# A graph network's middle stage: statistics instructions, centred weights, and normalised rows made by GpSimd

**Profiler page.** One profiled execution on the slowest core, in us unless ns is written; L12 is line 12 of the kernel. 1 busy time (PEld: TensorE's weight loads), 2 busy tenths in 40 slices (PEclk: granted clock), 3 DMA queues, 4 the chain that ended last, 5 costly groups with the idle time before them and its releaser, 6 DMA issues.

```text
span 1860.0 us, 58342 instructions
## 1 busy us (share of the span) xinstructions
PE 978.7 (53%) x16034; PEld 856.1 (46%) x16034; DVE 1396.4 (75%) x3714; ACT 920.9 (50%) x2802; POOL 1224.1 (66%) x1225
## 2 busy tenths in 40 slices
PE   0447787777767699377651454544545299400000
PEld 0336666666656588255541454544545288300000
DVE  2458999989998799899951454555555399599998
ACT  0387676766666433277762323333233233566663
POOL 0777777777775288555547777777777477754442
PEclk9777888888898799665675666666666599755555
DMA  2234555545554333255543444444444343233332
GB/s 58 42 73 112 128 120 128 123 116 123 122 120 104 94 99 99 87 197 198 199 161 78 96 104 105 111 100 108 104 104 112 74 107 101 77 107 105 110 111 80
DMA packets 278212, 204.39 MB, mean 110 GB/s; under 512 B 94470, under 2 KB 246461, under 8 KB 278142
## 3 DMA queue, kind: packets, MB, share of 16 engines
q1 hardware_dynamic: 235774, 165.84, 31.2%
q0 software_dynamic: 25088, 25.74, 8.0%
q10 hardware_dynamic: 17280, 11.99, 2.5%
HBM read 125.32 MB, written 77.73 MB: 109 GB/s over the span
## 4 chain that ended last, share of the span: by engine, by line
POOL 32%; DVE 24%; issue 20%; ACT 5%; DMA 5%; DVEq 4%; PE 4%; POOLq 2%; SPq 2%; ACTq 1%
POOL work L546 20%; POOL acc L298 9%; DVE work L1084 4%; DVE work L1069 3%; DVE work L946 2%; DVEq L293 2%; DMA work<-in_x 2%; POOL work L505 2%; DVE work L1074 2%; DVE onehot L890 2%; DVE acc L1005 1%; DVE work L957 1%; DVE work L947 1%; DMA idx_now<-idx 1%; PE bank L1177 1%
## 5 line engine op out<-in xcount | busy, mean ns | idle before, releaser
L1136 PE MATMUL bank<-steprow,onehot 128*128 128x65 bf16 (+1 forms) x14208 | 586.3, 207 | 327.1 <-DVE onehot L890 274.4
L1136 PEld LDWEIGHTS bank<-steprow,onehot 128*128 128x128 bf16 x14208 | 555.0, 107 | 358.4 <-DVE acc L298 190.4
L505 POOL DMA_INDIRECT work<-in_x,idx_now x392 | 426.8, 1089 | 164.0 <-issue 113.1
L546 POOL DMA_INDIRECT work<-hs_dram,idx_now x392 | 380.6, 971 | 133.6 <-issue 119.1
L298 POOL TENSOR_TENSOR acc<-acc,work 128x260 f32 (+1 forms) x240 | 194.6, 811 | 115.0 <-ACT work L656 51.9
L718 ACT ACTIVATE work<-work,ewe 128x64 f32<-128x64 f32 x392 | 98.9, 335 | 309.7 <-DMA work<-hs_dram,idx_now 309.7
L918 DVE TENSOR_TENSOR work<-work 128x520 f32<-128x520 f32 x98 | 67.6, 690 | 237.5 <-ACT work L598 237.3
L911 DVE TENSOR_SCALAR onehot<-node_of,rel 128x512 bf16<-128x512 bf16 x480 | 233.5, 563 | 12.9 <-PE bank L1136 12.7
L890 DVE TENSOR_SCALAR onehot<-node_of,rel 128x512 bf16<-128x512 bf16 x704 | 234.9, 375 | 0.0
L298 DVE TENSOR_TENSOR acc<-acc,bank 128x260 f32 (+1 forms) x352 | 147.6, 419 | 59.3 <-issue 50.2
L656 ACT ACTIVATE work<-bank 128x260 f32<-128x260 f32 (+1 forms) x240 | 91.0, 386 | 165.6 <-PE bank L1136 104.7
(11 more groups left out here) (183 smaller groups left out, 1781.5 us busy)
## 6 DMA issues: line engine op xcount, KB each, us to landing
steprow<-rows_dram SPq DMA_DIRECT2D x472, 97.5 KB
rows_dram<-work SPq DMA_DIRECT2D x98, 390.0 KB, 3.7
x_dram<-work SPq DMA_DIRECT2D x49, 256.0 KB, 2.0
hs_dram<-work SPq DMA_DIRECT2D x49, 256.0 KB, 2.2
work<-x_dram SPq DMA_DIRECT2D x49, 256.0 KB, 2.7
work<-in_ef SPq DMA_DIRECT2D x97, 128.0 KB
work<-in_x SPq DMA_DIRECT2D x48, 256.0 KB, 2.8
out<-work SPq DMA_DIRECT2D x48, 256.0 KB, 2.2
```

The costliest lines, as they stand in the source:

```text
L505: nc.gpsimd.indirect_dma_start(g1[u][:, o:o + D], None, x[:, :], bass.IndirectOffsetOnAxis(ap=idx_now[u][:, n:n + 1], axis=0)).then_inc(s_ ...
L546: nc.gpsimd.indirect_dma_start(g3[u][:, n * D:(n + 1) * D], None, hs_d[:, :], bass.IndirectOffsetOnAxis(ap=idx_now[u][:, n:n + 1], axis=0) ...
L1136: last = T.matmul(u[:, q, 0:cols], onehot[:, n, t, q * P:(q + 1) * P], steprow[:, 4 * v + n, t, part, 0:cols], start=(t == 0 and part == 0 ...
```

**Old kernel.**

| what | value |
|---|---|
| time, median of 3 | 1857.93 us (1852.25 to 1860.38) |
| profiled execution | 1861.82 us, span 1860.0 us |
| middle stage, first clamp-and-add (L1005) to last scaling (L701) | 762.2 to about 967 us |
| share of busy time, whole span | DVE 75%, POOL 66%, PE 53%, ACT 50% |
| busy in 850 to 900 us | DVE 49.11, ACT 36.18, PE 34.65, POOL 27.35 us |
| VectorE centring, L1013 | 0.90 us a batch |
| VectorE small scaling, L1021 | 0.77 us a batch |
| VectorE sums, L1011 and L1019 | 0.67 us a batch each |
| GpSimd addition of x, L527 | 1.19 us a batch |
| TensorE product, L1219, two per node pair | 384 ns mean of one |
| output stage: aggregation of statistics, L1074 | 21.2 us for 264 |
| output stage: logarithm L745, exponential L747 | 0.30 and 0.21 us each |

**Computes.**

```python
def layer0(x, ef, src, dst, W, b):          # softmax-weighted aggregation
    m = x[src] + ef
    seg_max = segment_max(m, dst)           # 0 where a node has no edge
    ex = exp(m - seg_max[dst])
    a = ex / maximum(segment_sum(ex, dst)[dst], 1e-38)
    agg = segment_sum(m * a, dst)
    return relu(agg @ W.T + b) + x

def layer1(x, src, dst, ew, W, bias, slope):
    deg = segment_sum(ew, dst)
    dinv = where(deg > 0, rsqrt(maximum(deg, 1e-12)), 0)
    h = x @ W.T
    out = segment_sum(h[src] * (dinv[src] * ew * dinv[dst])[:, None], dst) + bias
    return where(out > 0, out, slope * out)
# edges of layer1: the given ones and a self loop of weight 1 for each node

def layernorm(x):                            # over the 64 features
    return (x - mean(x)) / sqrt(var(x) + 1e-5)

x1  = layernorm(x + layer0(x, ...))          # middle stage, from relu on
out = layernorm(x1 + layer1(x1, ...))
```

**Change tried.** The first weights and b0 are halved, so that the middle stage forms z = relu(acc) + x, half of what it was, in one instruction of VectorE; eps becomes eps/4. Mean and variance of each node come from `bn_stats` and `bn_aggr` in place of two sums, a subtraction, a square and a scaling. The second weights are multiplied by a centring matrix once, so that TensorE transposes and multiplies z itself. The product is scaled by the node's inverse deviation times dinv (a small product on GpSimd). GpSimd makes x1 in two passes, subtract and multiply, into the two tiles `sq`. Inverse deviations are exp(-0.5 ln(var + eps/4)) on ScalarE. The lags and the rings of all engines' programs are new.

```diff
@@ -66,7 +66,8 @@
     node_of[:] = (Q * p[None, :] + np.arange(Q)[:, None])[None] - WIN // 2
     shift = np.zeros((P, P))
     shift[p[:64], p[:64] + 64] = 1.0
-    kept = np.concatenate([ident, shift], 1)
+    same_half = (p[:, None] // D == p[None, :] // D) / D
+    kept = np.concatenate([ident, shift, ident - same_half], 1)
     i = np.arange(HALF_BLOCKS)
     order = np.stack([4 * (i // 2) + i % 2, 4 * (i // 2) + 2 + i % 2])
...
@@ -208,9 +210,11 @@
         var, mean, rstd, rdin = [cb.take(NODES) for _ in range(4)]
         g3 = [cb.take(8 * D) for _ in range(4)]
         stats = [cb.take(8 * 6).rearrange("p (n s) -> p n s", s=6) for _ in range(2)]
-        mv = [cb.take(8 * 2).rearrange("p (n s) -> p n s", s=2) for _ in range(2)]
-        inv = [cb.take(8) for _ in range(2)]
+        mv = [cb.take(8 * 2).rearrange("p (n s) -> p n s", s=2) for _ in range(4)]
+        inv = [cb.take(8) for _ in range(4)]
         lnv = [cb.take(8) for _ in range(2)]
+        hdv = [cb.take(8) for _ in range(4)]
+        epsq = cb.take(1)
         epst, omslo = cb.take(1), cb.take(1)
         rows3_w = [cb.take(8 * R) for _ in range(2)]
...
@@ -451,14 +455,14 @@
 
             def store_x1(b, u, i):
                 sp.wait_ge(S["x1m"], b + 1)
-                sp.dma_start(own_view(x1_d, b), x1s[u].rearrange("p (n f) -> p n f", f=D)).then_inc(s_x1st[u], 16)
+                sp.dma_start(own_view(x1_d, b), sq[u].rearrange("p (n f) -> p n f", f=D)).then_inc(s_x1st[u], 16)
 
             def store_h(b, u, i):
                 sp.wait_ge(S["hs_out"], b + 1)
                 sp.dma_start(own_view(hs_d, b), hst[u].rearrange("p (n f) -> p n f", f=D)).then_inc(s_hsst[u], 16)
 
             sp.wait_ge(ph[0]["added"], STEPS)
-            staged(sp, (8, store_x1, 4), (11, store_h, 2), (0, load_x, 4))
+            staged(sp, (4, store_x1, 2), (6, store_h, 2), (0, load_x, 4))
...
@@ -522,17 +526,26 @@
             def by_node(t, b):
                 return t[:, bass.ds(8 * b, 8)].unsqueeze(2).broadcast_to([P, 8, D])
 
-            def add_x(b, u, i):
-                pool.wait_ge(S["z1"], b + 1)
-                nc.gpsimd.tensor_tensor(nodes(b), nodes(b), xin[u].rearrange("p (n f) -> p n f", f=D), ALU.add).then_inc(S["z"], 1)
-
-            def x1_mul(b, u, i):
-                pool.wait_ge(S["z_rstd"], b + 1)
+            pool.wait_ge(S["dinv_sqrt"], 1)
+            nc.gpsimd.tensor_tensor(dinv[:, :], dinv[:, :], rdin, ALU.mult).then_inc(S["dinv_ready"], 1)
+            pool.wait_ge(S["dinv_ready"], 1)
+
+            def node_scale(b, u, i):
+                pool.wait_ge(S["z_inv"], b + 1)
                 if not first(b, 4):
-                    pool.wait_ge(s_x1st[u], 16 * i)
-                    pool.wait_ge(S["x1_t"], b - 3)
-                nc.gpsimd.tensor_tensor(x1s[u].rearrange("p (n f) -> p n f", f=D), nodes(b), by_node(rstd, b), ALU.mult).then_inc(S["x1m"], 1)
-            staged(pool, (0, add_x, 4), (6, x1_mul, 4))
+                    pool.wait_ge(S["hs_out"], b - 3)
+                held(pool)
+                nc.gpsimd.tensor_tensor(hdv[u], inv[u], at(dinv[:, :], 8 * b, 8), ALU.mult).then_inc(S["z_hd"], 1)
+
+            def make_x1(b, u, i):
+                if not first(b):
+                    pool.wait_ge(s_x1st[u % 2], 16 * (2 * i + u // 2))
+                z = x1s[u].rearrange("p (n f) -> p n f", f=D)
+                y = sq[u % 2].rearrange("p (n f) -> p n f", f=D)
+                nc.gpsimd.tensor_tensor(y, z, mv[u][:, :, 0].unsqueeze(2).broadcast_to([P, BATCH, D]), ALU.subtract).then_inc(S["zc"], 1)
+                pool.wait_ge(S["zc"], b + 1)
+                nc.gpsimd.tensor_tensor(y, y, inv[u].unsqueeze(2).broadcast_to([P, BATCH, D]), ALU.mult).then_inc(S["x1m"], 1)
+            staged(pool, (2, node_scale, 4), (2, make_x1, 4))
 
 
...
@@ -664,25 +677,19 @@
             late_moves(ph[0])
 
 
-            nc.scalar.preload_act_table_set("sqrt_and_others")
             act.wait_ge(S["deg_max"], 1)
-            nc.scalar.activation(dinv[:, :], dinv[:, :], ACT.Sqrt).then_inc(S["dinv_sqrt"], 1)
-
-            def square(cen, sum2, done):
-                def f(b, u, i):
-                    act.wait_ge(S[cen], b + 1)
-                    if not first(b):
-                        act.wait_ge(S[sum2], b - 1)
-                    held(act)
-                    nc.scalar.activation(sq[u].rearrange("p (n f) -> p n f", f=D), accn[:, bass.ds(8 * b, 8), 0:D], ACT.Square).then_inc(S[done], 1)
-                return f
-
-            def deviation(var_ready, done):
-                def f(b, u, i):
-                    act.wait_ge(S[var_ready], b + 1)
-                    held(act)
-                    nc.scalar.activation(at(rstd, 8 * b, 8), at(var, 8 * b, 8), ACT.Sqrt).then_inc(S[done], 1)
-                return f
+            nc.scalar.activation(dinv[:, :], dinv[:, :], ACT.Ln).then_inc(S["dinv_ln"], 1)
+            act.wait_ge(S["dinv_ln"], 1)
+            nc.scalar.activation(dinv[:, :], dinv[:, :], ACT.Exp, scale=-0.5).then_inc(S["dinv_sqrt"], 1)
+
+            def inverse_z(b, u, i):
+
+                act.wait_ge(S["z_mv"], b + 1)
+                if not first(b, 4):
+                    act.wait_ge(S["x1m"], b - 3)
+                nc.scalar.activation(lnv[u % 2], mv[u][:, :, 1], ACT.Ln, bias=epsq).then_inc(S["z_ln"], 1)
+                act.wait_ge(S["z_ln"], b + 1)
+                nc.scalar.activation(inv[u], lnv[u % 2], ACT.Exp, scale=-0.5).then_inc(S["z_inv"], 1)
 
             def evac2(b, u, i):
                 act.wait_ge(S["x1_t"], b + 1)
@@ -693,15 +700,15 @@
             def scale_h(b, u, i):
 
                 act.wait_ge(S["hsp"], b + 1)
+                act.wait_ge(S["z_hd"], b + 1)
                 if not first(b):
-                    act.wait_ge(s_hsst[u], 16 * i)
+                    act.wait_ge(s_hsst[u % 2], 16 * (2 * i + u // 2))
                     act.wait_ge(S["hs_acc"], b - 1)
-                held(act)
                 for n in range(BATCH):
-                    last = nc.scalar.activation(hst[u][:, n * D:(n + 1) * D], h_p[u][:, n * D:(n + 1) * D], ACT.Copy,
-                                                scale=at(dinv[:, :], BATCH * b + n))
+                    last = nc.scalar.activation(hst[u % 2][:, n * D:(n + 1) * D], h_p[u % 2][:, n * D:(n + 1) * D], ACT.Copy,
+                                                scale=hdv[u][:, n:n + 1])
                 last.then_inc(S["hs_out"], 1)
-            staged(act, (2, square("z_cen", "z_sum2", "z_sq"), 2), (8, evac2, 2), (4, deviation("z_var", "z_std"), 2), (9, scale_h, 2))
+            staged(act, (2, inverse_z, 4), (3, scale_h, 4), (1, evac2, 2))
 
 
...
@@ -878,6 +884,9 @@
             link(V.scalar_tensor_tensor(idxf, quad_f, float(NODES - Q), idxf, ALU.mult, ALU.add))
             link(V.scalar_tensor_tensor(idxf, win_f, float(Q - P * NODES), idxf, ALU.mult, ALU.add))
             link(V.tensor_copy(idx_h[:, :], idxf))
+            dve.wait_ge(S["weights_d"], 16 * 7)
+            V.tensor_scalar(w0[:, :], w0[:, :], 0.5, None, ALU.mult)
+            V.tensor_scalar(b0r[:, 0:D], b0r[:, 0:D], 0.5, None, ALU.mult)
             V.memset(sc[:, 15:16], 0.0).then_inc(S["tables"], 1)
 
...
@@ -988,11 +997,11 @@
 
 
             dve.wait_ge(ph[0]["added"], STEPS)
+            V.tensor_scalar(rdin, accn[:, :, D], 0.0, None, ALU.is_gt)
+            V.memset(epsq, EPS / 4)
             V.tensor_scalar(dinv[:, :], accn[:, :, D], 1.0e-12, None, ALU.max).then_inc(S["deg_max"], 1)
-            V.tensor_scalar(rdin, accn[:, :, D], 0.0, None, ALU.is_gt)
-            dve.wait_ge(S["dinv_sqrt"], 1)
-            link(V.reciprocal(dinv[:, :], dinv[:, :]))
-            link(V.tensor_tensor(dinv[:, :], dinv[:, :], rdin, ALU.mult))
+            dve.wait_ge(S["w1_c"], 1)
+            V.tensor_copy(w1[:, :], bank[4][:, 0:P]).then_inc(S["w1_ready"], 1)
 
             def nodes(b):
                 return accn[:, bass.ds(8 * b, 8), 0:D]
@@ -1002,38 +1011,33 @@
 
             def relu_x(b, u, i):
                 dve.wait_ge(s_xin[u], 16 * (i + 1) + (16 if isinstance(b, int) and b == CHUNKS - 1 else 0))
-                V.scalar_tensor_tensor(nodes(b), nodes(b), 0.0, xin[u].rearrange("p (n f) -> p n f", f=D), ALU.max, ALU.add).then_inc(S["z1"], 1)
-
-            def centre(ready, summed, done):
-
-                def f(b, u, i):
-                    dve.wait_ge(S[ready], b + 1)
-                    V.reduce_sum(at(mean, 8 * b, 8), nodes(b), AX_X).then_inc(S[summed], 1)
-                    dve.wait_ge(S[summed], b + 1)
-                    V.scalar_tensor_tensor(nodes(b), by_node(mean, b), -1.0 / D, nodes(b), ALU.mult, ALU.add).then_inc(S[done], 1)
-                return f
-
-            def variance(ready, summed, done):
-                def f(b, u, i):
-                    dve.wait_ge(S[ready], b + 1)
-                    V.reduce_sum(at(var, 8 * b, 8), sq[u].rearrange("p (n f) -> p n f", f=D), AX_X).then_inc(S[summed], 1)
-                    dve.wait_ge(S[summed], b + 1)
```

(54 more changed lines are left out.)

**Effect.** New time over old: 1.0296, so slower.

The changed kernel takes 1911.21 us (median of four, 1909.27 to 1914.66) against 1858.61 us of before in the same runs: a ratio of 1.0296 with a 95% interval of 1.0269 to 1.0323, 52.6 us slower. The profiled execution has a span of 1907.5 us against 1860.0.

The account below looks back on a forecast made before the run. The prediction took a closed ring of waits to bound the middle stage: 10.6 us per two batches, 223 us for 42 batches, plus 15 filling and 22 draining, about 260 against 205; about 52 us lost gave 1910 us, range 1884 to 1932.

Parts of the forecast that it names:

- a ring: Middle stage: new lags close a loop of waits over two batches, some 10.6 us a round, 5.3 a batch.
- the stage's length: Middle stage from its first clamp-and-add: about 260 us against 205 before, so about 52 us lost.
- The step that VectorE's load falls: Middle stage: sums, centring, small scaling and reciprocal leave VectorE, from 3.8 to 3.9 us a batch to 2.8.
- The terms of the ring: Middle stage: scaling, PSUM copy, logarithm, exponential, GpSimd's product and passes, load, clamp-and-add and copy sum to 10.35 us.
- GpSimd's two passes: Middle stage: GpSimd's two passes for x1, 1.04 us each, are terms of the two-batch ring.
- the 15, the 42 and the 22: Middle stage: filling takes 15 us, about 42 batches run in the ring (223 us), draining takes 22 us.
- the heads: Ahead of the middle stage: halved weights, centred weights and the root by logarithm hide behind the first load.
- The strongest other side: Middle stage: ring stays open, VectorE sets about 3.0 us a batch, kernel near 1818 us; faster by over 0.5%: 0.08.

**Why the prediction was right.**

The forecast was 1910 us, the time 1911.2 us. In brief, VectorE loses a good quarter of its work, but the new lags close a ring, a loop of waits in which each link waits for the one before, through ScalarE, GpSimd, SyncE, the load of x and VectorE. It serves two batches a round, and its length, not any engine's load, sets the pace. The mechanism was right; that the total came within 1.2 us is in part luck, as the stage's length below shows.

**The main cause: an order of issue, not an engine's load.** Each engine works through the 49 batches in turns, and in one turn it runs each of its functions on a batch that lags by a fixed number. In the changed kernel ScalarE's scaling of h for batch b waits until VectorE has copied batch b-2 back into acc. This copy stands behind the clamp-and-add of batch b+4, which waits for the load of x; SyncE issues the load behind the store of x1 of batch b; and this x1 waits for ScalarE's logarithm and exponential, which stand behind the scaling of b-2. The chain of the changed kernel comes round in 10.76 us for two batches, 5.38 a batch against 3.92 before, and this is where the 52.6 us go. It is shown by the kernel with other lags alone: with the load of x first in SyncE's turn, both stores four turns late and the copy five turns late, and not one instruction of the work changed, it takes 1823.2 us, 88 us less than the changed kernel and 0.9815 of the kernel before.

**The step that VectorE's load falls: right.** It was forecast at 2.8 us a batch. Clamp-and-add 0.69, statistics 1.11, aggregation 0.64 and copy 0.42 make 2.86. From 800 to 950 us VectorE is busy for 74.18 us, in which 28 batches pass, and was busy for 146.57 us before with some 38. The work as such is a gain, and the order of the program eats it, as the kernel with other lags shows.

**The terms of the ring: right in sum, two of them too small.** The forecast summed 10.35 us for a round, some 10.6 with hand-offs; the trace says 10.76. From start to start in the round that begins at 882.29 us: copy into acc to scaling 0.45 (forecast 0.37), scaling to the copy out of PSUM 1.59 (1.74), from there with logarithm and exponential to GpSimd's small product 1.41 (1.09), small product 0.17 (0.2, estimated), first pass 1.12 (1.04), second pass and the way to the issue of the load 2.38 (2.43), load to clamp-and-add 3.03 (2.8), clamp-and-add to copy 0.61 (0.68). Too small were the way from ScalarE to GpSimd, by 0.32 (the exponential starts at 885.19 and takes 0.21, the product starts at 885.74), and the load, by 0.23: it landed in 2.67 us, and the clamp-and-add started 0.36 later.

**That GpSimd's two passes are links of the ring: right.** With the subtraction left out of x1, and nothing else of the work changed, the kernel took 1889.0 us in its one run, 22 less; the round shrank from 10.76 to 9.63 us. A pass costs 1.05 us of two batches while GpSimd idles for more than half of the time.

**The stage's length: right in total, by parts that cancel.** Forecast were 260 us from the first clamp-and-add: 15 of filling, 223 for 42 batches in the ring, 22 of draining. No row was given for the 15, the 42 and the 22. Measured are 261 us to the end of the last scaling: 6.3 to the first scaling (757.4 to 763.76), 237.1 for 44 batches in the ring (to 1000.86), and 17.9 for the rest. The ring is 14 us longer than forecast and the two ends together 13 shorter. The step from the stage to the kernel was uneven too: 260 less 205 is 55, and the forecast added 52, which gave 1910 and not 1913. The measured stage lost 57 and the kernel 52.6. In the profiled executions 3.3 us of the difference are an earlier first load (754.44 against 757.75); in the other variants of the changed kernel, with the same work ahead of it, that load started anywhere between 753.9 and 758.4.

**One step missed in detail: the start.** The forecast had the heads hide behind the first load both ways. Before, the reciprocal of the degrees' root (2.60 us) and a product stood ahead of the first clamp-and-add, 4.4 us after the first load was issued (757.75 to 762.15); now it is 3.0 us (754.44 to 757.42). That is 1.4 us, too little to matter.

**The strongest other side.** It said that VectorE would set 3.0 us a batch and the kernel would end near 1818 us if the ring didn't close. Opening the ring by lags gave 1823.2 us at 3.47 us a batch; VectorE's own 2.9 was not reached, as a shorter ring is left, in which SyncE's load stands behind the store of hs (6.74 us for two batches).

**What was overlooked until the experiments.** A ring can't be opened at one link without asking which is next. With VectorE's copy of hs (the scaled h) into acc ahead of the clamp-and-add, but behind the statistics, a pace of 4.25 us a batch was expected and 4.55 was measured (1876.8 us): the statistics of the neighbouring batch had become links of a ring over three batches, 13.7 us long. With the copy ahead of the statistics too, the pace was 4.16 us and the kernel took 1860.4 us, and now the scaling waited for the landing of the store of hs of b-2, which SyncE issues behind the store of x1 of b. With that store moved ahead of the store of x1 as well, 3.59 us and 1830.4 us. (The last two figures of time are of one run each.) The changed kernel already held this second leg in its last batches, where no load is left: scalings two batches apart start 8.1 us apart (1000.86, 1008.94 and 1017.04 us), and the last two of these three wait for that landing.

```profile
1000.86 1.74 ACT L708 ACTIVATE work<-bank,work 128x64 f32<-128x64 f32 x8 [4.76 <-DVE acc L1039]
...
1006.46 0.43 SPq L462 DMA_DIRECT2D hs_dram<-work  x1
...
1008.94 1.74 ACT L708 ACTIVATE work<-bank,work 128x64 f32<-128x64 f32 x8 [2.83 <-DMA hs_dram<-work]
```

These lines are the timeline of the changed kernel (start us, us, engine, line, op). The store issued at 1006.46 us releases the scaling at 1008.94.

**What to carry to other kernels.**

When the lags of a software pipeline change, write down for each set of reused buffers who waits for whom, including the orders within each engine's turn, and follow the waits until they close into a ring; a ring's length divided by the number of batches that it spans is its pace, and the slowest ring sets the pace of the stage when it is slower than every engine by its own load. A pass given to an idle engine is off the chain only if what waits for it is: here a load of the next input stood behind it in SyncE's queue. Two things to try: loads that depend on nothing but a free buffer ahead of the stores in the issuing engine's turn, and the last reader of a pair of buffers as few turns behind its writer as the work allows. Here both together gave 88 us.

**What the runs showed of the hardware.**

VectorE's float32 copy of 128 x 512 takes 0.42 us where GpSimd is idle and mostly 1.06 to 1.17 us where it starts within a pass of GpSimd (128 x 512 float32, two inputs). In the timeline of the kernel with the copy ahead of the clamp-and-add:

```profile
881.59 1.05 POOL L545 TENSOR_TENSOR work<-work 128x512 f32<-128x512 f32 x1
881.83 1.09 DVE L1039 COPY acc<-work 128x512 f32 x1
```

The pass ends at 882.64 and the copy at 882.92, 0.28 us after it. Nearly all copies that start within a pass end 0.27 to 0.29 us after it, in the variants of the changed kernel too, and so do those at 1005.23 and 1013.33 us of the changed kernel. The trace looks as if the copy waited for the pass to end. The Trainium skill ("SBUF — State Buffer", section "Who interferes with whom") says that VectorE in a two-port mode and GpSimd exclude each other for a whole instruction on a shared pair of ports; the trace agrees with it. Where the copy starts first, GpSimd pays: in the kernel with the copy first of all and the store of hs ahead, a copy from 865.32 took 0.43 us, and the pass that began at 865.43 took 1.22 in place of 1.05. The clamp-and-add, which reads two tensors, rose from 0.69 to as much as 1.52 us where it met a pass, in the kernel with the copy ahead of the clamp-and-add and the store of hs ahead of the store of x1. So moving an instruction in time changed its price by a factor of two and a half, without any change to it.
